# Packing four heads' score stacks in partitions 0-95, with the maxima rows in 96-103

### Which function is being tuned?

```python
q = (xn @ wq + bq).reshape(B, S, NUM_HEADS, HEAD_DIM)   # layer 0: then rotated (rope); layer 1: not
k = ...; v = ...
scores = jnp.einsum('bshd,bthd->bhst', q, k) / jnp.sqrt(HEAD_DIM)      # layer 1: / sqrt(256)
scores = jnp.where(causal, scores, -jnp.inf)
probs = jax.nn.softmax(scores, axis=-1)
out = jnp.einsum('bhst,bthd->bshd', probs, v).reshape(B, S, KEY_DIM)
return out @ wo + bo + residual                          # layer 1: out @ W_proj.T
```

### What does the change do?

Each head's stack loses its padding and its two maxima rows: the heads stand one behind the other in partitions 0 to 95 (four heads of 24 in layer 0, two of 48 in each tile of layer 1). Partitions 96 to 103 hold two rows (high and low part) of each of the four heads' maxima. They are made by four 128-wide products into one bank and copied from there into `q_st` itself, in layer 1 into both of its tiles by one copy; `q_less` and the product that added q are gone. In `k_st`, rows 96 and up are one where the row belongs to the head (`own`) and zero elsewhere. Since one q operand now serves several heads with the other heads' rows of k zero, maxima units of more than one head are written as products up to 512 wide, and so is the last unit's mask.

```diff
+LEAD = 96
+TAIL = LEAD + 2 * HPG
...
-            "v": ..., "nm": sb("nm", [P, q_tiles, TPB, P], F32R)}
+            "v": ..., "nm": sb("nm", [P, TPB, TAIL], F32R)}
...
-        for n in range(q_tiles):
-            put(("nm", t, n), t + 1, 1 + n, t + 1, 2 + n)
+        put(("nm", t, 0), t + 1, 1, t + 1, 2)
...
+    PER_TILE = LEAD // (3 * DIMS)
+    Q_TILES = HPG // PER_TILE
...
-                nc.scalar.copy(q_less[:, n, :], bank(name)[:, :]).then_inc(free(name), 1)
+                nc.scalar.copy(q_st[t % STACKS][LEAD:TAIL, :, :],
+                               bank(name)[LEAD:TAIL, :].unsqueeze(1).to_broadcast([TAIL - LEAD, Q_TILES, SEQ]))\
+                    .then_inc(free(name), 1)
...
-            def clear_stack(i, count):
-                nc.scalar.copy(k_st[i][:, :, :], level(0, k_st[i][:, :, :])).then_inc(cleared_rows, 1)
-                nc.scalar.copy(q_st[i][:, :, :], level(0, q_st[i][:, :, :])).then_inc(q_zeroed, 1)
-                act.wait_ge(cleared_rows, count)
+            def clear_stack(i):
+                nc.scalar.copy(k_st[i][0:LEAD, :, :],
+                               keep["level"][0:LEAD, 0:1].unsqueeze(1).to_broadcast([LEAD, HPG, SEQ])).then_inc(cleared_rows, 1)
                 put_ones(i)
 
             def put_ones(i):
-                for h in range(HPG):
-                    base = h % PER_TILE * SLOT
-                    rows = k_st[i][base:base + SLOT, h, :]
-                    nc.scalar.copy(rows, keep["level"][base:base + SLOT, 1:2].to_broadcast([SLOT, SEQ])).then_inc(ones_in, 1)
+                nc.scalar.copy(k_st[i][LEAD:P, :, :], keep["own"][LEAD:P, :].unsqueeze(2).to_broadcast([P - LEAD, HPG, SEQ]))\
+                    .then_inc(ones_in, 1)
...
             def max_unit(t, k):
...
-                for h, i, at in max_work(k):
-                    if n < HPG:
-                        pe.wait_ge(first_keys[h], 16)
-                    wd = (i + 1) * P
-                    last = nc.tensor.matmul(ps[:, at:at + wd], q_st[t % STACKS][:, h // PER_TILE, i * P:wd],
-                                            k_st[t % STACKS][:, h, 0:wd], start=True, stop=(k < 10),
+                work = max_work(k)
+                i, wd = work[0][1], (work[0][1] + 1) * P
+                together = min(len(work), PER_TILE)
+                for n in range(0, len(work), together):
+                    h, _, at = work[n]
+                    last = nc.tensor.matmul(ps[:, at:at + together * wd], q_st[t % STACKS][0:LEAD, h // PER_TILE, i * P:wd],
+                                            k_st[t % STACKS][0:LEAD, h:h + together, 0:wd], start=(n == 0), stop=(k < 10),
                                             skip_group_check=True)
-                    if k == 10:
-                        last = mask(ps, at + i * P)
+                if k == 10:
+                    last = nc.tensor.matmul(ps[:, :], identb[:, :], mask_q[:, :].unsqueeze(1).to_broadcast([P, HPG, P]),
+                                            start=False, stop=True, skip_group_check=True)
...
             def prob_unit(t, k):
-                if k == 0 or (k == 2 and Q_TILES == 2):
-                    emptied(pe, ("nm", t, k // 2))
+                if k == 0:
+                    emptied(pe, ("nm", t, 0))
...
-                    last = nc.tensor.matmul(ps[:, at:at + wd], k_st[t % STACKS][:, h, j * P:(j + 1) * P],
-                                            q_less[:, h // PER_TILE, j * P:SEQ], start=True, stop=True,
+                    last = nc.tensor.matmul(ps[:, at:at + wd], k_st[t % STACKS][0:TAIL, h, j * P:(j + 1) * P],
+                                            q_st[t % STACKS][0:TAIL, h // PER_TILE, j * P:SEQ], start=True, stop=True,
...
-            def less(t, n):
+            def less(t):
...
                 for i in range(TPB):
-                    nc.tensor.matmul(ps[:, i * P:(i + 1) * P], nm[:, n, i, :], identr[:, :], start=(i == 0), stop=False,
-                                     skip_group_check=True)
-                nc.tensor.matmul(ps[:, :], identr[:, :], q_st[t % STACKS][:, n, :], start=False, stop=True,
-                                 skip_group_check=True).then_inc(m_full[FILL[name][0]], 1)
+                    last = nc.tensor.matmul(bank(name)[0:TAIL, i * P:(i + 1) * P], nm[:, i, :], identr[:, :], start=True,
+                                            stop=True, skip_group_check=True)
+                last.then_inc(m_full[FILL[name][0]], 1)
```

More of the change, by code:

```diff
@@ L174, in stack_buffers @@
             "k_st": [sb(f"k_st{i}", [P, HPG, SEQ], F32R) for i in range(STACKS)],
-            "v": sb("v", [P, 2, TPB, HEADS, VW]), "nm": sb("nm", [P, q_tiles, TPB, P], F32R)}
+            "v": sb("v", [P, 2, TPB, HEADS, VW]), "nm": sb("nm", [P, TPB, TAIL], F32R)}
 def need(eng, sem, count):
@@ L215, with misc_plan @@
 PARTS = {"pr": 2, "v": 2, "out": 2, "lg": TPB}
-def misc_plan(rope, q_tiles):
+def misc_plan(rope):
     start, done = {}, {}
@@ L305, in attention_phase @@
     SHARED = TILE_HEADS // HPG
-    FILL, FIRST, FINAL, FILLS_AT, DONE_AT = misc_plan(rope, Q_TILES)
+    FILL, FIRST, FINAL, FILLS_AT, DONE_AT = misc_plan(rope)
     held_sems = []
@@ L332, in attention_phase @@
         q_st, k_st, v, nm = stacks["q_st"], stacks["k_st"], stacks["v"], stacks["nm"]
-        q_less = sb("q_less", [P, Q_TILES, SEQ], F32R)
         probs = sb("probs", [P, PROBS, SEQ])
@@ L365, in attention_phase @@
         wide_in, wide_hi, wide_lo = sem("wide_in"), sem("wide_hi"), sem("wide_lo")
-        q_zeroed = sem("q_zeroed")
         gates, get_at = route["gates"], route["get_at"]
@@ L453, in load_stacks @@
                     sp.wait_ge(b_full, (t - STACKS + 1) * PROBS)
[L454 to L457, removed]
+                elif not rope or t == 2:
+                    sp.wait_ge(cleared_rows, 1 if rope else t + 1)
                 for which in range(2):
@@ L462, in load_stacks @@
                         tile_no, at = divmod(g * HPG + h, TILE_HEADS)
-                        base = h % PER_TILE * SLOT
-                        rows = slice(base + ROWS.start, base + ROWS.stop)
+                        rows = slice(h % PER_TILE * 3 * DIMS, (h % PER_TILE + 1) * 3 * DIMS)
                         dst = (q_st[t % STACKS][rows, h // PER_TILE, :], k_st[t % STACKS][rows, h, :])[which]
@@ L827, in _ @@
             if not rope:
-                clear_stack(0, 1)
-                nc.scalar.copy(nm[:, :, :, :], level(0, nm[:, :, :, :])).then_inc(v_zeroed, 1)
+                clear_stack(0)
+                nc.scalar.copy(nm[:, :, 0:LEAD], level(0, nm[:, :, 0:LEAD])).then_inc(v_zeroed, 1)
                 clear_values(2 * TPB + 1)
                 for i in range(1, STACKS):
-                    clear_stack(i, i + 1)
+                    clear_stack(i)
             if rope:
@@ L838, in _ @@
                 put_ones(1)
-                clear_stack(2, 1)
+                clear_stack(2)
                 upper(0, 0)
@@ L906, in _ @@
         def _(pe):
-            def mask(ps, at):
-                return nc.tensor.matmul(ps[:, at:at + P], identb[:, :], mask_q[:, :], start=False, stop=True,
-                                        skip_group_check=True)
             def max_unit(t, k):
@@ L915, in max_unit @@
                 need(pe, a_free, n - A_BANKS + 1)
-                for h, i, at in max_work(k):
-                    if n < HPG:
-                        pe.wait_ge(first_keys[h], 16)
-                    wd = (i + 1) * P
-                    last = nc.tensor.matmul(ps[:, at:at + wd], q_st[t % STACKS][:, h // PER_TILE, i * P:wd],
-                                            k_st[t % STACKS][:, h, 0:wd], start=True, stop=(k < 10),
+                if n < HPG:
+                    pe.wait_ge(first_keys[n], 16)
+                work = max_work(k)
[5 more added lines that the diff above has]
+                                            k_st[t % STACKS][0:LEAD, h:h + together, 0:wd], start=(n == 0), stop=(k < 10),
                                             skip_group_check=True)
-                    if k == 10:
-                        last = mask(ps, at + i * P)
+                if k == 10:
+                    last = nc.tensor.matmul(ps[:, :], identb[:, :], mask_q[:, :].unsqueeze(1).to_broadcast([P, HPG, P]),
+                                            start=False, stop=True, skip_group_check=True)
                 last.then_inc(a_full, 1)
@@ L931, in prob_unit @@
                 need(pe, exps, n - B_BANKS + 1)
-                if k == 0 or (k == 2 and Q_TILES == 2):
-                    emptied(pe, ("nm", t, k // 2))
+                if k == 0:
+                    emptied(pe, ("nm", t, 0))
                 for h, j, at in prob_work(k):
                     wd = SEQ - j * P
-                    last = nc.tensor.matmul(ps[:, at:at + wd], k_st[t % STACKS][:, h, j * P:(j + 1) * P],
-                                            q_less[:, h // PER_TILE, j * P:SEQ], start=True, stop=True,
```

(50 more changed lines are left out.)

### What did one profiled run look like?

One profiled execution on the slowest core, in us unless ns is written; L12 is line 12 of the kernel. 1 busy time (PEld: TensorE's weight loads), 2 busy tenths in 40 slices (PEclk: granted clock), 3 DMA queues, 4 the chain that ended last, 5 costly groups with the idle time before them and its releaser, 6 DMA issues. The chain is left out here.

```text
span 1038.3 us, 17900 instructions
## 1 busy us (share of the span) xinstructions
PE 957.4 (92%) x6076; PEld 766.7 (74%) x6076; DVE 605.2 (58%) x1972; ACT 495.7 (48%) x897; POOL 434.4 (42%) x410
## 2 busy tenths in 40 slices
PE   7899999997789999999992989999999789999997
PEld 5566766675589999999992656676767478888886
DVE  6677787877524444444444687786676235454535
ACT  7356556665104443433347265656666444333332
POOL 4453444425623223322336544554253544524233
PEclk9899999998889999999996899999999979999999
DMA  5443222201232333233104752624321010202111
GB/s 191 146 162 129 70 72 92 72 22 36 81 132 80 121 131 123 100 131 131 66 20 134 240 185 87 209 77 144 121 62 31 1 52 1 93 22 92 60 54 41
DMA packets 51968, 98.95 MB, mean 95 GB/s; under 512 B 7579, under 2 KB 23835, under 8 KB 51766
## 3 DMA queue, kind: packets, MB, share of 16 engines
q1 hardware_dynamic: 48822, 89.62, 25.5%
q0 software_dynamic: 3072, 8.39, 2.5%
HBM read 61.63 MB, written 36.36 MB: 94 GB/s over the span
## 5 line engine op out<-in xcount | busy, mean ns | idle before, releaser
L864 ACT ACTIVATE a_probs<-a_ps_b 128x512 f32<-128x512 f32 x320 | 187.7, 603 | 112.3 <-PE a_ps_b L936 109.8
L1181 DVE CUSTOM_DVE_ANT_0 a_masked_s<-a_ps_a,a_mask_f 128x512 f32<-128x512 f32 (+1 forms) x256 | 153.4, 620 | 83.2 <-PE a_ps_a L920 78.9
L920 PE MATMUL a_ps_a<-a_k_st,a_q_st 128*128 128x256 f32 (+3 forms) x512 | 191.6, 421 | 10.5 <-DVE a_nmax L1181 6.0
L529 POOL TENSOR_SCALAR_AFFINE_SELECT a_probs<-a_probs 128x512 f32<-128x512 f32 x128 | 80.5, 644 | 160.7 <-ACT a_probs L864 160.6
L920 PEld LDWEIGHTS a_ps_a<-a_k_st,a_q_st 128*128 128x128 f32 x512 | 95.9, 198 | 59.2 <-DVE a_nmax L1181 31.1
L936 PE MATMUL a_ps_b<-a_q_less,a_k_st 128*128 128x384 f32 (+3 forms) x512 | 134.0, 325 | 3.9 <-ACT a_probs L864 3.1
L1927 PE MATMUL exp_ps_o<-w_both,exp_h_hi 128*128 128x512 f32 x320 | 115.5, 402 | 0.0
L936 PEld LDWEIGHTS a_ps_b<-a_q_less,a_k_st 128*128 128x128 f32 x512 | 89.2, 192 | 29.4 <-ACT a_probs L864 18.3
L1845 ACT ACTIVATE exp_h_hi<-exp_ps_u 128x320 fp32r<-128x320 f32 x128 | 54.3, 438 | 87.2 <-PE exp_ps_u L1910 87.2
L2075 POOL TENSOR_TENSOR dense_h_lo<-dense_mixed,dense_h_hi 128x512 fp32r<-128x512 f32 x40 | 53.1, 1328 | 101.7 <-ACT dense_h_hi L2140 101.7
L1884 DVE SCALAR_TENSOR_TENSOR exp_h_lo<-exp_ps_u,exp_h_hi 128x320 fp32r<-128x320 f32 x128 | 61.4, 490 | 56.3 <-ACT exp_h_hi L1845 55.4
(11 more groups left out here) (290 smaller groups left out, 2127.4 us busy)
## 6 DMA issues: line engine op xcount, KB each, us to landing
w_raw<-in_m_w SPq DMA_DIRECT2D x16, 1024.0 KB, 5.6
scratch<-a_hi SPq DMA_DIRECT2D x24, 512.0 KB, 3.0
dense_mix_rows<-mix_rows SPq DMA_DIRECT2D x9, 768.0 KB, 6.3
scratch<-a_lo SPq DMA_DIRECT2D x24, 256.0 KB, 3.2
a_q_st<-scratch SPq DMA_DIRECT2D x64, 96.0 KB, 2.2
a_k_st<-scratch SPq DMA_DIRECT2D x64, 96.0 KB, 2.4
exp_rows<-dispatched SPq DMA_DIRECT2D x9, 640.0 KB, 3.9
dispatched<-kept_sub SPq DMA_DIRECT2D x9, 512.0 KB, 2.9
```

Of the source, the lines that this page charges most:

```text
L529: nc.gpsimd.affine_select(out=blocks, in_=blocks, compare_op=ALU.is_ge, fill=0.0, base=0, pattern=[[0, HPG], [1, P]], channel_multiplier=- ...
L864: nc.scalar.activation(probs[:, k, :], ps_b[k % B_BANKS][:, :], ACT.Exp, scale=scale).then_inc(exps, 1)
L920: last = nc.tensor.matmul(ps[:, at:at + wd], q_st[t % STACKS][:, h // PER_TILE, i * P:wd], k_st[t % STACKS][:, h, 0:wd], start=True, stop= ...
L1181: nc.vector.tensor_tensor_reduce(masked_s[n % 2][:, 0:wd], ps[:, 0:wd], mask_f[:, SEQ - wd:SEQ], -1.0, -NEG, ALU.add, ALU.min, nmax[:, t % ...
```

### How long did it take before?

| What | Value |
|---|---|
| three runs | 1037.42, 1039.01, 1040.25 us |
| profiled execution, span | 1038.3 us |
| TensorE busy over the span | 957.4 us, 92% |
| VectorE, ScalarE, GpSimd busy | 605.2, 495.7, 434.4 us |
| scores for the maxima (L920), TensorE | 512 instructions, 191.6 us |
| scores for the probabilities (L936), TensorE | 512 instructions, 134.0 us |
| 130 to 180 us (in layer 0's attention): TensorE, VectorE, ScalarE busy | 48.08, 39.64, 29.67 us |
| 700 to 750 us (in layer 1's attention): the same | 50.00, 32.63, 31.74 us |

### Did it help?

Change in run time: -0.73%.

The kernel with the change takes 1031.86 us, the median of four runs (1028.67 to 1032.89), against 1039.63 us for the kernel before, run beside it: a ratio of 0.9927, 95% interval 0.9905 to 0.9948, or 7.8 us less. The profiled execution took 1032.89 us, with a span of 1031.2.

What follows compares the result with a forecast made beforehand. The prediction took TensorE, busy 92% of the span, to bound the kernel where the change acts. Savings of 4.5 + 4 + 1, or 9.5 us, less 1.5 for waits on VectorE, gave 1031 us, range 1020 to 1038.

Steps and rivals of the forecast that it cites:

- The identity product of q: Layer 0, every step: removing this product from TensorE's path saves 0.28 us, 4.5 us over 16 steps.
- The last maxima unit as wide products: Both layers: two 512-wide products take 0.58 us in place of 0.71, saving 0.13 us a step, 4 us over 32 steps.
- A unit of two heads as one product: Two-head maxima units: one product saves about nothing, since the columns are the same.
- Layer 1's saved rounds: Layer 1: the 1 us saved per step becomes a wait on ScalarE's copy; the first probability product starts where it started.
- The way to slower that was feared: Layer 1's wide copy ends 0.6 us later each step, VectorE swallows layer 0's saving: 1043 us; slower by over 0.3%: 0.10.
- The clearing ahead of layer 1: Before layer 1: clearing the stacks loses its copies of q, saving 1 to 2 us, 1 in the sum.
- Waits on VectorE: 1.5 us taken off the gain, as VectorE already holds back the maxima's transposition in layer 0.

### Why was the prediction right?

The main cause of the 7.8 us is that TensorE, whose work sets the length of most steps in both attention layers, makes the last maxima unit of each step as two or three wide products, with as many weight loads, in place of four narrow scores and four narrow masks: the unit with the two products behind it went from 1.03 to 0.76 us. With this part alone on the old kernel the time was 1033.57 us against 1038.51 beside it; with everything else of the change and narrow units it was 1038.38 against 1038.93.

Point by point, with each step as the forecast of 1031 us put it:

- The identity product of q, put at 0.28 us a step in layer 0, 4.5 us in all. Right in mechanism and nearly in size: the packed stacks with narrow units shorten a usual step of layer 0 by 0.24 to 0.30 us, 3.1 us over the first twelve, and one such product put back into each of layer 0's steps in the changed kernel cost 0.21 to 0.27 us a step. The packing alone still shows only 0.5 us in the time of the whole kernel: in its profiled execution two steps of layer 0 at a lower granted clock gave 2.5 us of this back, and layer 1's steps grew.
- The last maxima unit as wide products, put at 0.13 us a step, 4 us in 32 steps. This term was half of what was measured: the unit with the two products behind it takes 0.27 us less, and with the wide products alone nine of layer 0's first twelve steps were 0.14 to 0.31 us shorter, and most of layer 1's 0.24 to 0.31. The forecast put the wide form at 0.58 us, and it took 0.44. The narrow form's 0.71 us was not set by its columns, since the wide form has the same; it had eight products and eight weight loads in place of two and two, and no run tells these apart.
- A unit of two heads as one product, put at nothing. Right: from its start to the next product it took 0.32 us before (168.76 to 169.08) and 0.31 after (164.94 to 165.25).
- Layer 1's saved rounds (a round is the transposition of a step's maxima), put at nothing because the copy of the maxima rows ends when it ended before. Right: TensorE waited 0.92 us in each of the 16 steps for the copy of 1.0 us, and the first probability product came 1.77 us after the round began, against 1.72. Filling the wait with two products of 512 columns cost nothing (1031.11 us); making the copy in two halves took 0.4 us off a usual step (1026.97 us). With the packing alone a usual step of layer 1 even grew by 0.1 us. The way to slower that was feared, a copy that ends 0.6 us later than the old first half, did not come: it ended 1.62 us after the round began, and the old first half 1.57.
- The clearing ahead of layer 1, put at 1 to 2 us, with 1 in the sum. Not seen: the last product of the experts comes 4.04 us earlier than before (544.65 to 540.61), layer 1's first maxima unit 4.15 (583.81 to 579.66), so the shorter clearing was worth 0.1 us. The copies of q had not been on the path to it.
- Waits on VectorE, put at 1.5 us back. Right in kind: in three of layer 0's first twelve steps the wide units gained nothing (0.00 to 0.07 us longer with the wide units alone). At the end of two of them the transposition waits for VectorE's maxima, and with the wide units the wait grew from 0.87 to 1.16 us and from 0.98 to 1.25. With 0.27 us a step that is some 0.8 us.
- Not foreseen: the granted clock. The changed kernel ran at 1.2 GHz in two stretches near 200 and 215 us and at the end of layer 1 (and for 6.8 us early in layer 1, where VectorE set the pace and nothing was lost), and after these stretches 4.0 and 3.3 us of its lead were gone. It got 2.7 us back in the second mixture of experts, where its mean granted clock was 0.96 against 0.95, and 2.4 us between layer 0's last round and the experts, where the clock was the same and the cause stays open.

So the right total comes from a wide unit that saved twice its term, a clearing that saved nothing, and a balance of the clock that nobody forecast. The mechanisms of the main terms were right; that 1031 came within 1 us of 1031.86 is in part luck.

### What carries over to other kernels?

Count products and weight loads before columns where products are narrow: a product of 128 columns in float32 cost 0.18 us with its mask here, where the same columns in the wide form cost 0.11. Merging the products of heads that can share one operand gained in both layers; taking a whole product away gained in one layer only. When work is removed from an engine that works in order, look for what the next instruction on it needs: where that comes from another engine, the saving turns into a wait, and the remedy is to make the other engine hand over in parts. Here a copy that served two operands at once was cut in two, and that brought by the medians another 4.9 us (1031.86 to 1026.97).

### What was not expected of the hardware?

A copy's time went by the elements of one partition, not by the partitions: 128x512 took 0.586 us in the old kernel, 8x512 0.577 and 8x1024 1.005, so packing the rows into eight partitions by itself saved ScalarE nothing. The Trainium skill ("ScalarE: Activation LUTs", What ACT_TABLE_LOAD costs) gives 186 ns and 0.833 ns an element of a partition for an ACTIVATE with immediate scale and bias. The slope agrees with these copies, 0.836 ns between the two sizes of eight partitions, and their constant is some 35 ns less.

The granted clock fell with the packing. Between 190 and 230 us it was 1.00 in the kernel before and with the wide products alone, and 0.83 to 0.96 in all five kernels with packed stacks; between 800 and 825 us it was 0.93 and 1.00 against 0.70 to 0.86. Ahead of the first fall the changed kernel's TensorE had waited 1.1 and 1.3 us for VectorE; but the kernel before waited 1.1 and 1.0 us there and kept the full clock. Each is one profile a kernel, and what tips it was not tried. It is not the code of the stretch alone: with the copy in two halves, and with two products put into layer 1's wait, layer 0 has the same instructions as in the changed kernel, but the fall near 215 us did not come; the step that took 16.47 us in the changed kernel took 13.54 and 13.53 there.

The clock differs between runs of one kernel as well, and the time goes with it. The kernel before took from 1030.98 us at a mean granted clock of 0.968 to 1043.39 us at 0.954, and the changed kernel's four runs had 0.950 to 0.958. Where both had 0.958, the changed kernel took 1028.67 us (one run) and the kernel before 1038.04 to 1039.35 (five runs), so the change may be worth more at an equal clock than the 7.8 us; no run holds the clock fixed, and this is not shown.
